# Attention scores from two float32r parts in 64-row tiles of two heads, in place of three bf16 parts through HBM

**Profiler page.** One profiled execution on the slowest core, in us unless ns is written; L12 is line 12 of the kernel. 1 busy time (PEld: TensorE's weight loads), 2 busy tenths in 40 slices (PEclk: granted clock), 3 DMA queues, 4 the chain that ended last, 5 costly groups with the idle time before them and its releaser, 6 DMA issues.

```text
span 194.8 us, 3525 instructions; the slowest of 8 cores (190.4 to 194.8 us)
## 1 busy us (share of the span) xinstructions
PE 155.7 (80%) x1320; PEld 97.1 (50%) x1320; DVE 115.5 (59%) x309; ACT 80.6 (41%) x150; POOL 46.5 (24%) x110
## 2 busy tenths in 40 slices
PE   0478898939802905999999999999999999999554
PEld 0377676828701503565656454544555565555322
DVE  4697455177105007688977999989998310050781
ACT  2315757067024002111113656566475865673110
POOL 3446306075105000000000322132322441222200
PEclk9999999997985675799999999999999999999995
DMA  5889203978999977987840004940000000000002
GB/s 158 241 263 241 75 0 85 207 231 179 211 258 209 221 178 208 225 222 202 196 88 3 0 0 110 198 190 1 4 0 3 2 5 0 3 3 0 0 2 108
DMA packets 13241, 22.08 MB, mean 113 GB/s; under 512 B 2272, under 2 KB 8928, under 8 KB 12584
## 3 DMA queue, kind: packets, MB, share of 16 engines
q1 hardware_dynamic: 13160, 21.85, 43.9%
q10 hardware_dynamic: 64, 0.01, 0.1%
HBM read 15.79 MB, written 5.24 MB: 108 GB/s over the span
## 4 chain that ended last, share of the span: by engine, by line
PE 52%; DMA 15%; DVE 14%; SPq 6%; ACT 5%; POOL 4%; issue 3%; ACTq 0%; POOLq 0%
DMA k_parts<-split 12%; PE banks L951 12%; PE banks L1055 12%; PE banks L1006 11%; PE banks L1040 7%; PE banks L1063 4%; SPq L415 4%; DVE junk L754 3%; POOL w_lo L499 2%; DMA ks<-in_x 2%; POOL ln_rstd L492 2%; PE banks L962 1%; DVE ln_stat L685 1%; DVE xT_lo L698 1%; DVE split L805 1%
## 5 line engine op out<-in xcount | busy, mean ns | idle before, releaser
L651 ACT ACTIVATE pt<-banks 128x512 f32<-128x512 f32 (+3 forms) x72 | 41.8, 598 | 19.2 <-PE banks L1040 18.8
L754 DVE CUSTOM_DVE_ANT_0 junk<-banks,strip 128x512 bf16<-128x512 f32 x64 | 42.7, 686 | 5.1 <-PE banks L951 4.6
L951 PE MATMUL banks<-ks,qs 96*128 96x512 bf16 x96 | 38.5, 404 | 7.8 <-DVE mx L754 7.6
L527 POOL TENSOR_SCALAR_AFFINE_SELECT pt<-pt 32x128 f32<-32x128 f32 x64 | 19.6, 308 | 91.7 <-ACT pt L651 91.2
L1055 PE MATMUL banks<-pt,vg 128*32 128x128 f32 (+7 forms) x576 | 30.3, 284 | 0.7 <-ACT oT L619 0.6
L1040 PE MATMUL banks<-qs,ks 106*128 106x128 bf16 (+7 forms) x288 | 28.4, 219 | 0.1
L1040 PEld LDWEIGHTS banks<-qs,ks 106*128 106x128 bf16 x288 | 20.7, 98 | 10.4 <-issue 4.0
L757 DVE TENSOR_REDUCE mx<-banks 128x1 f32<-128x512 f32 x32 | 22.0, 688 | 3.8 <-PE banks L951 3.6
L951 PEld LDWEIGHTS banks<-ks,qs 96*128 96x128 bf16 x96 | 9.5, 99 | 28.0 <-DVE mx L754 14.1
L798 DVE SCALAR_TENSOR_TENSOR rest<-banks,bias_qk,split 128x512 f32<-128x512 f32 (+1 forms) x12 | 7.9, 656 | 23.7 <-ACT split L568 23.7
L1006 PE MATMUL banks<-wv_hi,xT_hi 128*128 128x512 f32 x32 | 14.0, 555 | 9.0 <-POOL wv_lo L504 9.0
(11 more groups left out here) (96 smaller groups left out, 197.0 us busy)
## 6 DMA issues: line engine op xcount, KB each, us to landing
ks<-k_parts SPq DMA_DIRECT2D x24, 256.0 KB, 5.5
k_parts<-split SPq DMA_DIRECT2D x8, 384.0 KB, 7.3
ks<-in_x SPq DMA_DIRECT2D x8, 256.0 KB, 5.9
qs<-q_terms SPq DMA_DIRECT2D x4, 384.0 KB, 7.8
ks<-in_wk SPq DMA_DIRECT2D x4, 256.0 KB, 6.4
ks<-in_wq SPq DMA_DIRECT2D x4, 256.0 KB, 7.3
ks<-in_wv SPq DMA_DIRECT2D x1, 1024.0 KB, 10.9
wo_sb<-in_wo SPq DMA_DIRECT2D x1, 1024.0 KB, 8.3
```

Source lines behind the costliest of these rows:

```text
L527: pool.affine_select(out=blk, in_=blk, compare_op=ALU.is_ge, fill=0.0, base=0, pattern=[[0, HG], [1, OWN]], channel_multiplier=-1).then_in ...
L651: act.activation(dst, src, ACT.Exp, scale=Q_SCALE).then_inc(s_exp, 1)
L754: dve.tensor_tensor_reduce(junk[:, AT[x] % RING, :], ring_bank(x), strip[:, :], 1.0, LOW, ALU.add, ALU.max, dst).then_inc(s_emptied, 1)
L951: pe.matmul(bank, qs[0:TERMS, t, j, i * P:(i + 1) * P], ks(t)[0:TERMS, j, c * CH:(c + 1) * CH], start=True, stop=True).then_inc(s_filled, 1)
```

**Starting point.**

- time, median of 3 runs: 196.93 us (196.88 to 197.45)
- the profiled execution's own time: 196.6 us
- its span, slowest core: 194.8 us
- spans of the 8 cores: 190.4 to 194.8 us
- TensorE busy: 155.7 us, 80%
- VectorE, ScalarE, GpSimd busy: 115.5, 80.6, 46.5 us
- DMA: 22.08 MB in 13241 packets

**Computes.**

```python
x = x + attention(layernorm(x))          # x: (2, 1024, 512), float32
# attention: h = 32, hd = 16
q = (x @ Wq.T + bq); k = (x @ Wk.T + bk); v = (x @ Wv.T + bv)
scores = einsum('bhqd,bhkd->bhqk', q, k) / sqrt(hd)
scores = where(causal, scores, -inf)
out = einsum('bhqk,bhkd->bhqd', softmax(scores), v)
return out @ Wo.T + bo
x = x + experts(layernorm(x))            # router, top 2 of 8, rank 16
```

**Change tried.** q and k are cut into two float32r parts (ScalarE, VectorE). Three products of parts and one more row for each dimension make 64 rows for one head, so two heads stand above each other in the 128 partitions of a stack. The parts go from one place in SBUF to the other, with no copy in HBM. The fourth row of each dimension holds -1 on the side of the keys and zero on that of the queries, save for two rows with the two parts of the maximum. The mask rows are gone: GpSimd multiplies the block on the diagonal by a column of ones and zeros. The transposed scores always take all 256 queries as moving columns, in the last round too; the exponential reads the part that is wanted. Max units come in pairs of heads, projections of v are put between those of k and q, 16 instead of 12 units of a later round are made early, and the first units come after the eighth projection.

```diff
-PARTS = 3
-Q_PART = (0, 0, 0, 1, 1, 2)
-K_PART = (0, 1, 2, 0, 1, 0)
-TERMS = HD * len(Q_PART)
+PARTS = 2
+Q_PART = (0, 0, 1)
+K_PART = (0, 1, 0)
+TERMS = len(Q_PART)
+SLOTS = TERMS + 1
+HALF = P // 2
+MAX_ROWS = (TERMS, TERMS + 32)
+HP = HT // 2
-PROJ = ([("k", 0, 0), ("k", 1, 0), ("k", 2, 0), ("k", 0, 1), ("q", 0, 0), ("k", 1, 1), ("q", 1, 0),
-         ("k", 2, 1), ("q", 2, 0), ("k", 3, 0), ("k", 3, 1), ("q", 3, 0)]
-        + [("v", i, 0) for i in range(TT)])
+PROJ = [("k", 0, 0), ("k", 1, 0), ("k", 2, 0), ("k", 0, 1), ("q", 0, 0), ("k", 1, 1), ("q", 1, 0),
+        ("v", 0, 0), ("v", 1, 0), ("k", 2, 1), ("q", 2, 0), ("v", 2, 0), ("v", 3, 0),
+        ("k", 3, 0), ("k", 3, 1), ("q", 3, 0), ("v", 4, 0), ("v", 5, 0), ("v", 6, 0), ("v", 7, 0)]
-SB = 4
+SB = 6
-UNITS = [(j, i, c) for j in range(HT) for i in range(QT) for c in range(i + 1)]
+UNITS = [(2 * jp + h, i, c) for jp in range(HP) for i in range(QT) for c in range(i + 1) for h in range(2)]
-EARLY = 12
+EARLY = 16
-FIRST_UNITS, ROOMS = NSPLIT, (4, 5, 5, 5, 5, 5, 5, 3)
+ROOMS = {7: 4, 8: 4, 9: 2, 10: 2, 11: 4, 12: 4, 13: 2, 14: 2, 15: 2, 16: 4, 17: 4, 18: 4, 19: 4}
...
+            def move_parts(u):
+                kind, t, c = PROJ[u]
+                n = CUTS.index(u)
+                b = n % SB
+                sp.wait_ge(s_hi, n + 1)
+                for term in sorted(range(TERMS), key=lambda m: (K_PART if kind == "k" else Q_PART)[m]):
+                    part = (K_PART if kind == "k" else Q_PART)[term]
+                    if part:
+                        sp.wait_ge(s_lo, n + 1)
+                    if kind == "k":
+                        dst = ks(t)[term:P:SLOTS, :, c * CH:(c + 1) * CH].bitcast(U32)
+                        src = split[:, b, part, :].bitcast(U32)
+                    else:
+                        dst = qs[term:P:SLOTS, t, :, :].bitcast(U32)
+                        src = split[:, b, part, 0:NQ].bitcast(U32)
+                    sp.dma_start(dst, src).then_inc(s_moved[b], 16)
+            def copy_minus_ones(t):
+                sp.dma_start(ks(t)[TERMS:P:SLOTS].bitcast(U32), ks(0)[TERMS:P:SLOTS].bitcast(U32)).then_inc(s_rows[t], 16)
...
# GpSimd, in a step on the diagonal
+                    blk = pt[:, p % PB, :, 0:OWN]
+                    pool.tensor_scalar(blk, blk, -LOW, seen[:, 0:1], ALU.min, ALU.mult).then_inc(s_seen, 1)
+                    pool.wait_ge(s_seen, sum(DIAG[:p + 1]))
...
# ScalarE, ahead of its first work
+            act.activation(ks(0).rearrange("p j l -> p (j l)"), minus_one[:, 0:1].to_broadcast([P, HP * L]),
+                           ACT.Copy).then_inc(s_minus, 1)
...
# VectorE
+            dve.tensor_copy(q_flat[:, 0:2 * HP * NQ], zero[:, 0:1].to_broadcast([P, 2 * HP * NQ])).then_inc(s_zero, 1)
...
-            def rest_1(n):
...
-            def part_3(n):
...
+            def cut_low(u):
+                kind, t, _ = PROJ[u]
+                n, w = CUTS.index(u), CH if kind == "k" else NQ
+                dve.wait_ge(s_hi, n + 1)
+                dve.scalar_tensor_tensor(out=split[:, n % SB, 1, 0:w], in0=banks[:, PROJ_BANK + u % PROJ_BANKS, 0:w],
+                                         scalar=bias_qk[:, "qk".index(kind), t:t + 1],
+                                         in1=split[:, n % SB, 0, 0:w].bitcast(F32), op0=ALU.add,
+                                         op1=ALU.subtract).then_inc(s_lo, 1)
...
# TensorE, a max unit
-                    pe.matmul(bank, qs[0:TERMS, t, j, i * P:(i + 1) * P], ks(t)[0:TERMS, j, c * CH:(c + 1) * CH],
+                    h, jp = j % 2 * HALF, j // 2
+                    pe.matmul(bank, qs[h:h + HALF, t, jp, i * P:(i + 1) * P], ks(t)[h:h + HALF, jp, c * CH:(c + 1) * CH],
                               start=True, stop=True).then_inc(s_filled, 1)
...
# TensorE, the transposed scores of a step
                 for a in range(HG):
                     j = (g * HG + a) % HT
-                    if p < LAST_ROUND:
-                        dst = banks[:, pair + a // 2, a % 2 * NQ:a % 2 * NQ + w]
-                    else:
-                        dst = banks[:, pair, a * P:a * P + w]
-                    m = pe.matmul(dst, ks(t)[0:ROWS, j, kb * P:(kb + 1) * P], qs[0:ROWS, t, j, q0:q1], start=True, stop=True)
+                    x, h, jp = a // 2, a % 2, j // 2
+                    dst = banks[:, pair + h, x * NQ:(x + 1) * NQ]
+                    half = slice(h * HALF, (h + 1) * HALF)
+                    m = pe.matmul(dst, ks(t)[half, jp, kb * P:(kb + 1) * P], qs[half, t, jp, :], start=True, stop=True)
```

More of the change, by code:

```diff
@@ L19 @@
 F32R = mybir.dt.float32r
+U32 = mybir.dt.uint32
 P = 128
@@ L45 @@
 LOW = -3e38
-PARTS = 3
-Q_PART = (0, 0, 0, 1, 1, 2)
-K_PART = (0, 1, 2, 0, 1, 0)
-TERMS = HD * len(Q_PART)
[L52 to L57, removed]
-PROJ = ([("k", 0, 0), ("k", 1, 0), ("k", 2, 0), ("k", 0, 1), ("q", 0, 0), ("k", 1, 1), ("q", 1, 0),
-         ("k", 2, 1), ("q", 2, 0), ("k", 3, 0), ("k", 3, 1), ("q", 3, 0)]
-        + [("v", i, 0) for i in range(TT)])
+PARTS = 2
[9 more added lines that the diff above has]
+        ("k", 3, 0), ("k", 3, 1), ("q", 3, 0), ("v", 4, 0), ("v", 5, 0), ("v", 6, 0), ("v", 7, 0)]
 NPROJ = len(PROJ)
-NSPLIT = sum(kind != "v" for kind, _, _ in PROJ)
+CUTS = [u for u in range(NPROJ) if PROJ[u][0] != "v"]
+NSPLIT = len(CUTS)
 PROJ_BANK, PROJ_BANKS = 2, 4
-SB = 4
+SB = 6
 TPC = CH // P
@@ L80, with loads_upto, cuts_upto @@
 PIECES = [("k", 0), ("k", 1), ("k", 2), ("q", 0), ("q", 1), ("k", 3), ("q", 2), ("q", 3)]
-PLACES = (0, 1, 2, 3, 0, 3, 1, 2)
+PLACES = (0, 1, 2, 3, 0, 1, 3, 0)
 STAGE = 4
-CUT_AFTER = {3: [("w", 4)], 4: [("w", 5)], 5: [("w", 6)], 6: [("wv", 0)], 7: [("w", 7)], 8: [("wv", 1)], 9: [("wv", 2)], 10: [("wv", 3)]}
+CUT_AFTER = {2: [("wv", 0)], 3: [("w", 4), ("wv", 1)], 4: [("wv", 2)], 5: [("w", 5), ("wv", 3)], 6: [("w", 6), ("w", 7)]}
 def place_before(n):
-    return PLACES.index(PLACES[n])
+    return max(m for m in range(n) if PLACES[m] == PLACES[n])
+def loads_upto(n):
+    return sum(PLACES[m] == PLACES[n] for m in range(n + 1))
+def cuts_upto(u):
+    return sum(v <= u for v in CUTS)
 def inverted(i):
@@ L144, in width, with pairs @@
     return STEPS[p][3] - STEPS[p][2]
-FIRST_UNITS, ROOMS = NSPLIT, (4, 5, 5, 5, 5, 5, 5, 3)
+ROOMS = {7: 4, 8: 4, 9: 2, 10: 2, 11: 4, 12: 4, 13: 2, 14: 2, 15: 2, 16: 4, 17: 4, 18: 4, 19: 4}
+def pairs(items):
+    out = []
+    for x in items:
+        second = x[0] == "max unit" and UNITS[x[2]][0] % 2 == 1
+        if second:
+            out[-1].append(x)
+        else:
+            out.append([x])
+    return out
 def ring_schedule():
@@ L159, in ring_schedule @@
     tail = []
-    room = dict(zip(range(FIRST_UNITS, NPROJ), ROOMS))
     items = [("max unit", 0, v) for v in range(NU)] + [("max unit", 1, v) for v in range(4)]
     items += [("max rows", 0)] + [("max unit", 1, v) for v in range(4, EARLY)]
-    for u in room:
-        after_proj[u], items = items[:room[u]], items[room[u]:]
-    assert not items
+    chunks = pairs(items)
+    for u in ROOMS:
+        while chunks and len(after_proj[u]) + len(chunks[0]) <= ROOMS[u]:
+            after_proj[u] += chunks.pop(0)
+    assert not chunks, len(chunks)
     for t in range(NT - 1):
@@ L178, in ring_schedule @@
             done += width(p) + P
-            upto = len(items) * done // whole
-            after_step[p] += items[at:upto]
+            upto = len(chunks) * done // whole
+            for c in chunks[at:upto]:
+                after_step[p] += c
             at = upto
@@ L198 @@
 AT = {x: k for k, x in enumerate(RING_ITEMS)}
-MAX_ROWS_UNIT = max(u for u in range(NPROJ) if ("max rows", 0) in AFTER_PROJ[u])
 EMPTIED = {x: n + 1 for n, x in enumerate(x for x in RING_ITEMS if x[0] != "att")}
@@ L203, with in_bank_before @@
 RING = len(RING_BANKS)
+LATE_ITEMS = sum(len(AFTER_PROJ[u]) for u in range(NPROJ)) + sum(len(AFTER_STEP[p]) for p in range(LAST_ROUND))
+BANK_OF = [k % RING if k < LATE_ITEMS else (k - LATE_ITEMS) % 2 for k in range(len(RING_ITEMS))]
+def in_bank_before(k):
+    return max((m for m in range(k) if BANK_OF[m] == BANK_OF[k]), default=None)
 ST_BANK = 2
-LATE_BANK = 3
+LATE_BANKS = (7, 3)
 O_BANK = 6
@@ L212, in up_bank, with moved_upto @@
 def up_bank(n):
-    return SPARE_BANK if n == len(UPS) - 1 else LATE_BANK + 2 * UPS[n][0]
+    return SPARE_BANK if n == len(UPS) - 1 else LATE_BANKS[UPS[n][0]]
 ROUTER_OPS, RT_SHIFTED = 14, 4
-IDENT_CONSTS, POOL_CONSTS = 4, 10
+IDENT_CONSTS, POOL_CONSTS = 2, 6
 VEC_CONSTS = 3 + E
[L222 to L229, removed]
+def moved_upto(n):
+    return 16 * TERMS * (n // SB + 1)
 def block_kernel(nc, x, xq, wq, bq, wk, bk, wv, bv, wo, bo, down, rb, lb, kpos, qpos, out):
-    k_parts = nc.dram_tensor("k_parts", [NT, PARTS, P, L], BF16).ap()
-    q_terms = nc.dram_tensor("q_terms", [NT, len(Q_PART), P, NQ], BF16).ap()
     with ExitStack() as ctx:
@@ L257, in block_kernel @@
         ln_shift = sb("ln_shift", [P, TT + QT])
[L258 to L263, removed]
+        qs = sb("qs", [P, NT, HP, NQ], F32R)
```

(173 more changed lines are left out.)

161 lines of the change are left out of this document (61 added, 100 removed).

**Effect.** The kernel now needs 1.5% more time.

The changed kernel took 201.88 us, the median of four runs (199.52 to 203.96), against 196.99 us before. The ratio is 1.015, with a 95% interval from 1.010 to 1.021, so the change makes the kernel about 1.5% slower.

The account below looks back on a forecast made before the run. The prediction took the way through HBM to bound the kernel up to 105.5 us and TensorE to set the steps' pace after that. It summed 196.9 - 24 + 2 - 7 + 3 to about 171 us, range 163 to 183 us.

Parts of the forecast that it names:

- GpSimd's added work has three steps of slack: In the steps, GpSimd's added multiplication was claimed to be covered by three steps of slack, with no time in the sum.
- If the two heads of a pair run at the same time, each saves 0.11 us, 6 us in all: In the steps, the 56 max units left were each to save 0.11 us by running heads in pairs, 6 us in all.
- The scores pay for 256 columns ... 3 us more: In the steps, transposed scores widen from about 130 columns; 14 us more one after another, nothing side by side, 3 us expected.
- Their end near 81 us: 24 us are saved: Before the steps, projections, early max units and short waits were to end near 81 us instead of 105.5, saving 24 us.
- less 2 us: In the projections, 2 us of the saving kept back for moves and VectorE's 40 early units.
- The other side: Strongest way to a slower kernel: no pair overlap and projections held until 102 us, about 207 us; slower had chance 0.06.
- No pair overlaps: First half of the slower case: in the steps, heads run one after the other, 14 us more and no gain from units.
- late projections: Second half of the slower case: VectorE's units among the projections and the moves' queue hold the projections until 102 us.

**Why the prediction was wrong.**

Predicted were 171 us (163 to 183), and faster; measured were 201.9 us, 1.5% slower. The projections came out 5 us worse than predicted. The steps came out 20.7 us worse and the tail 3.6 us: the multiplication on GpSimd, with the half clock behind it, makes 11.3 us of these, and the 64-row scores and units 13.2 us. The first of them turned the gain into a loss. Without it there would have been a gain, but 190.8 us would still have been above the range.

**The main cause of the loss: "GpSimd's added work has three steps of slack".** The new multiplication by ones and zeros was put at nothing in the sum, as the product with v follows three steps behind the exponential. This step failed. Slack hides the delay of one operation, not the rate of a stream of them. GpSimd's work for a step with a diagonal block grew from 0.31 us to 1.07 us from start to start; the kernel before takes 9.0 us for eight wide steps, 1.12 us each, but of its last 32 steps the first eight take 5.85 us, 0.73 us each. There the operation set the pace, TensorE waited behind it, and its granted clock then fell to 0.50 on seven of eight cores (on one of them at 145 us, for 10 us). In the 16 steps where it struck, the pace alone cost about 2.5 us (on the core that kept its clock) and the half clock about 5 us more (on three that did not). With the operation left out, the time from the first to the last exponential fell from a median of 86.7 to 79.25 us and the tail from 22.35 to 18.55 us, 11.3 us in all; with the same operation on VectorE in the last 32 steps, nothing left out, the kernel took 190.8 us, 3.1% faster than before, and kept its full clock in those steps. Added to the kernel before it cost 12 us (209.3 and 209.4 us). The profile of the kernel before had GpSimd's work at 308 ns per step; the new operation, on four times the partitions, was never priced.

On whether VectorE should have had it, the Trainium skill's page "GPSIMD Engine Reference", section "3.1 Elementwise — side-by-side cycle accounting", keeps it as the rule to use VectorE for elementwise work. The traces agree: 707 ns against 286 ns for the same 128 x 128 elements.

**"If the two heads of a pair run at the same time, each saves 0.11 us, 6 us in all".** A max unit is a head's scores of 128 queries by 512 keys, and the change makes them for two heads at a time in 64-row tiles. The two matmuls of a pair do start together, but each visit to the 64-row mode has a price of its own. Among full-array matmuls a pair costs 0.60 us, two 96-row bf16 units cost 0.48 us, and a 64-row unit alone costs 0.63 us. The overlap pays for the visit and no more.

**"The scores pay for 256 columns ... 3 us more".** This step failed too. Side by side the four scores of a step were to take near 0.26 us. They take 0.43 us in most steps, hardly less than the 0.44 us that four heads one after the other take with 256 columns; over 72 steps that is an estimated 11 us above the 0.28 us of the mean width, not 3. The kernel before needed 0.32 us for 128 columns and 0.19 us for 32. In 64-row tiles the same widths take 0.37 and 0.33 us, so at 128 columns the tiles add 0.05 us and the added columns 0.06 us, at 32 columns 0.14 and 0.10 us. The kernel before, given 256 columns in its first 48 steps and nothing else, took 8.3 us more from the first to the last exponential.

Together with the units the prediction had the steps 4 us shorter; without the GpSimd operation they were 9.2 us longer: 3.2 us in the first five groups of eight steps, 5.1 us from there to the last exponential, and about 0.9 us before the first group. The five groups took 47.0 us, 43.8 before; they took 45.6 us with the max units placed singly, and 45.5 us with only the wanted columns. So the placing in pairs costs 1.4 us of the 3.2 and the columns 1.5 us, if the two add up, which no run tried. How the 5.1 us divide was not isolated, as the run with the wanted columns fell to half clock there.

**"Their end near 81 us: 24 us are saved", less 2 us, said of the projections.** The mechanism was right: with the parts moved inside SBUF and not through HBM, TensorE was busy all of 66 to 75 us where it had worked 1.98 of 9 us. The size was 5 us too good (first exponential 16.9 us earlier, not 22). Two terms are of that size together: TensorE waited 3.2 us for the low part of v's weights on GpSimd at 35 to 39 us, and 20 pairs cost 12.0 us where 40 units at 0.23 to 0.24 us each, as in the kernel before, would be 9.6 us. Neither was taken out alone in a run.

**The other side was named with half of its price.** "No pair overlaps" and late projections should have given 207 us. The first half of that came largely true: 14 us had been put on it, the scores of a step take as long as without overlap, pairs of units gained nothing where that was measured, and without the GpSimd operation the steps were 9.2 us longer. The projections were not late, and what brought the time to that side was GpSimd and the clock, which no term of the prediction had. That the measured 201.9 us lie near 207 us is in part luck. A full clock in the steps was taken for granted; the kernel before has 1.00 there.

**What to carry to other kernels.**

When an operation is added to an engine off the critical path, compare its rate per step with the quickest steps, not its delay with the lag: here 1.07 us a step was free in the wide steps and cost 11 us with the narrow ones and the tail, the half clock behind it included. Count a change of TensorE's tile shape as a price per visit, about 0.4 us here between full-array matmuls, and let several matmuls share it. And when a change gives TensorE less to do in a stretch, look at the granted clock there before trusting the gain.

**What the runs showed of the hardware.**

- The clock fell behind two quite different things: steps paced by GpSimd (both in the changed kernel, 18.63 us busy of the 20.00 us before it, and in the kernel before with the operation added), and 64-row scores with 32 to 128 columns, where TensorE was hardly idle before it (15.86 us of 16.00). In the second case it did not come back for 37 us and more, though the matmuls then followed each other without a gap (19.00 us busy of 19.00). With bf16 parts on 106 rows and equally narrow columns the clock was 1.00 in the steps of the kernel before.
- With the multiplication left out in both, leaving out the columns that nobody reads made the kernel slower: 225.4 to 227.8 us in six runs, against 190.4 to 205.9 us in four. While the clock was full the narrow columns were the faster ones (45.5 against 47.0 us for 40 steps).
- Core 1 of the changed kernel had half clock from about 101 to 121 us while it was busy, and one core of the run without the multiplication from about 100 to 121 us; most cores did not. It costs such a core 5 to 7 us and makes the time of the chip, as the slowest core counts. What sets it off on one core and not on another stays open.
- A 64-row matmul pair starts together, but the first and the last in a series between other tile shapes lose time: four scores of 256 columns, two at a time, take 0.43 us, as long as four of them one after the other on 106 rows (0.44 us).
